# A decoder block on eight cores: the order of work in the quantised layers, and the first weight's load in two pieces

### What does this kernel compute?

```python
x = layernorm(x + L0_attn_ref(x, Wq, Wk, Wv, Wo, rms_w))          # x: (4, 512, 512) f32
x = layernorm(x + L0_xattn_ref(x, fside (4,512,512), ctx (4,512,256)))
x = layernorm(x + L0_ffn_ref(x, gate_up_packed, gate_up_scales, down_packed, down_scales))

def L0_attn_ref(x, ...):      # 16 heads of 32, decaying linear attention in chunks of 128 tokens
    q, k, v = x @ Wq, x @ Wk, x @ Wv;  q, k = rotary(q), rotary(k)
    per chunk: scores = (q @ k.T) * decay_mask;  out = scores @ v + (q * decay) @ kv
               kv = r**128 * kv + (k * decay).T @ v
    return rms_norm(out, rms_w) @ Wo

def smooth_quant_linear(x, w):                 # the quantised layer
    s = sqrt(max|x| per feature / max|w| per feature)
    xs, ws = x / s, w * s
    x_scale, w_scale = max|xs| per row / 127, max|ws| per row / 127
    return round(xs / x_scale) @ round(ws / w_scale).T * x_scale * w_scale.T

def L0_xattn_ref(x, guw, dw):                  # per batch element; two quantised layers
    gate, up = split(smooth_quant_linear(x, guw));  a = silu(gate) * up
    return smooth_quant_linear(a, dw)

def L0_ffn_ref(x, ...):                        # fp4 weights with scales per 128 inputs, 1408 hidden
    h = silu(x @ Wg.T) * (x @ Wu.T);  y = h @ Wd.T
    return y / rms(y)
```

### What does the change do?

- The eight quantised chunks come in the order w0 w1 x0 x1 w2 w3 x2 x3 (before: w0 x0 w1 x1 w2 w3 x2 x3). All four token chunks are scaled on GpSimd; before, chunk 3 was scaled on VectorE. VectorE rounds the last chunk (before: ScalarE), and ScalarE makes its copy out of PSUM (before: VectorE).
- On TensorE the turnings `xq2` and `xq3` stand ahead of `gu0` and `gu1`; before, they stood between `gu1` and `gu2`, and between `gu2` and `gu3`. ScalarE copies `w_scale` out before `chunk_out(4)`.
- The load of `wq` is issued as two loads of half the size, and ScalarE waits for the second only at its third piece.
- The last chunk's sum of squares goes through two GpSimd additions and one small matmul instead of four, behind `output_lo(3)`. `x1_root(3)` stands ahead of a `dn` copy. The features of `x_max` 2 are turned behind those of `w_max` 2 and 3.
- Three `dn` tiles move behind the second quantised layer's matmuls (place 6), from places 4 and 5. Matmuls with no use (`keep_clock`) are added ahead of the turnings `a_max` and of `a_row`.
- The second layer norm is done for both token chunks on VectorE; before, ScalarE normalised chunk 0. TensorE turns chunk 0 as soon as it is there.

The hunk that only edits the list of semaphores and one tile's allocation is cut.

```diff
--- before.py
+++ after.py
@@ -98,8 +98,7 @@
            "a_max0": 2, "a_max1": 4, "a_max2": 6, "a_max3": 7, "a_row": 3, "vs0": 5, "vs1": 0, "v_scale": 1, "aq": 2, "vq1": 4, "vq0": 6,
            "ey0": 2, "ey1": 3, "x2T0": 4, "x2T1": 5, "x2T2": 6, "x2T3": 7, "out0": 2, "out1": 3}
 
-QUANTISED = [("w", 0), ("x", 0), ("w", 1), ("x", 1), ("w", 2), ("w", 3), ("x", 2), ("x", 3)]
-OUT_ON_VECTOR = (5, 7)
+QUANTISED = [("w", 0), ("w", 1), ("x", 0), ("x", 1), ("w", 2), ("w", 3), ("x", 2), ("x", 3)]
 for _n, (_of, _c) in enumerate(QUANTISED):
     BANK_OF[f"{_of}q{_c}"] = (2, 4, 6, 7)[_n % 4]
 
@@ -108,7 +107,7 @@
 BESIDE = {}
 for _place, _count in (
         [(("late", 0), 1)]
-        + [(("expert", 0), 2), (("expert", 1), 2), (("expert", 2), 1), (("expert", 3), 1), (("expert", 4), 2), (("expert", 5), 2)]):
+        + [(("expert", 0), 2), (("expert", 1), 2), (("expert", 2), 1), (("expert", 3), 1), (("expert", 4), 1), (("expert", 6), 3)]):
     BESIDE[_place] = [_tiles.pop(0) for _ in range(_count)]
 assert not _tiles
 BESIDE["expert", 0] += [("v_max", 0), ("v_max", 1)]
@@ -188,8 +187,8 @@
     yield from scores(2)
     yield from several(("kv", 2), ("v", 3), ("attn", 2), ("qT", 3), ("kT", 3), ("y", 2))
     yield from scores(3)
-    yield from several(("ss", 2), ("x_max", 1), ("w_max", 0), ("attn", 3), ("w_max", 1), ("y", 3), ("ss", 3), ("x_max", 2),
-                       ("w_max", 2), ("w_max", 3))
+    yield from several(("ss", 2), ("x_max", 1), ("w_max", 0), ("attn", 3), ("w_max", 1), ("y", 3), ("ss", 3), ("w_max", 2),
+                       ("w_max", 3), ("x_max", 2))
     yield from at("late", 0)
     yield from at("expert", 0)
     yield MAX_BANKS["x_max", NC - 1], ("x_max", NC - 1)
@@ -201,7 +200,7 @@
     yield from at("expert", 2)
     yield from expert("x_row", "ws0", "ws1", "ws2", "ws3")
     yield from expert(*(f"{of}q{c}" for of, c in QUANTISED[:6]))
-    yield from expert("w_scale", "gu0", "gu1", "xq2", "gu2", "xq3", "gu3")
+    yield from expert("w_scale", "xq2", "gu0", "xq3", "gu1", "gu2", "gu3")
     yield from expert(*(f"a_max{c}" for c in range(NC)))
     yield from at("expert", 3)
     yield from at("expert", 4)
...
@@ -363,7 +362,9 @@
     decays = TABLE["q_decay"][0]
 
     def load_weight(p, weight):
-        sp.dma_start(m["raw"][:, p], weight).then_inc(s[f"w{'qkv'[p]}_in"], 16)
+        for half in range(2 if p == 0 else 1):
+            ks = slice(half * 2, half * 2 + 2) if p == 0 else slice(0, NK)
+            sp.dma_start(m["raw"][:, p, ks], weight[:, ks]).then_inc(s["wq_in_too" if p == 0 and half else f"w{'qkv'[p]}_in"], 16)
 
     def load_table(lo, hi, loaded):
         sp.dma_start(m["tab"][:, lo:hi], a["table"][:, lo:hi]).then_inc(s[loaded], 16)
@@ -437,6 +438,8 @@
     def weight_hi(p):
         act.wait_ge(s[f"w{'qkv'[p]}_in"], 16)
         for k in range(NK):
+            if p == 0 and k == 2:
+                act.wait_ge(s["wq_in_too"], 16)
             nc.scalar.activation(m["wqkv_hi"][:, p, k, :], m["raw"][:, p, k, :], ACT.Copy).then_inc(s["w_hi"], 1)
 
     def output_weight_hi():
@@ -545,8 +548,8 @@
     rms_root(3)
     weights_out(2)
     weights_out(3)
+    x1_root(3)
     beside("late", 0)
-    x1_root(3)
     beside("expert", 0)
 
 
@@ -586,18 +589,18 @@
     nc.scalar.activation(m["x_row"][:, :], bank("x_row", 0)[:, :], ACT.Copy).then_inc(drain("x_row", 0), 1)
     load_table(ACT.Silu)
     round_chunk(0)
-    round_chunk(2)
+    round_chunk(1)
     chunk_out(0)
     chunk_out(1)
     chunk_out(2)
     round_chunk(4)
     round_chunk(5)
     chunk_out(3)
-    chunk_out(4)
-    round_chunk(7)
     wait_full(act, "w_scale", 0)
     nc.scalar.activation(m["w_scale_row"][:, :], bank("w_scale", 0)[:, :], ACT.Copy).then_inc(drain("w_scale", 0), 1)
+    chunk_out(4)
     chunk_out(6)
+    chunk_out(7)
     for c in range(NC):
         wait_drained(act, f"gu{c}", 0)
         nc.scalar.activation(act_s[:, c, 0:HALF], act_s[:, c, 0:HALF], ACT.Silu).then_inc(s["h_silu_done"], 1)
@@ -605,7 +608,6 @@
     beside("expert", 3)
     smooth_root(1)
     beside("expert", 4)
-    beside("expert", 5)
     act.wait_ge(s["a_row_inv_done"], 1)
     for c in range(NO):
         to_integers(m["a_own"][:, c, :], m["a_own"][:, c, :], m["a_rows"][:, 2, c:c + 1]).then_inc(s["a_rounded"], 1)
@@ -621,10 +623,6 @@
     for c in range(NO):
         act.wait_ge(s["x2_var_done"], c + 1)
         nc.scalar.activation(m["f_small"][:, 2, c:c + 1], m["mv"][:, c, 1:2], ACT.Sqrt, bias=eps).then_inc(s["x2_root_done"], 1)
-    act.wait_ge(s["x2_shift_done"], 1)
-    nc.scalar.activation(m["x2p"][:, 0, :].rearrange("p (k r n) -> p k n r", k=NK, r=4),
-                         m["x1_own"][:, 0, :].rearrange("p (k n r) -> p k n r", k=NK, r=4), ACT.Identity,
-                         bias=m["x2_shift"][:, 0:1], scale=m["ln"][:, 1, 0:1]).then_inc(s["x2p_first"], 1)
     beside("expert", 7)
     load_table(ACT.Silu)
 
@@ -768,6 +766,7 @@
     scale_columns()
     add_squares(2)
     column_ratios()
+    add_squares(3)
 
 
     pool.wait_ge(s["own_half_set"], 1)
@@ -787,7 +786,8 @@
     scaled_tokens(0)
     scaled_tokens(1)
     scaled_tokens(2)
-    round_tokens(1)
+    round_tokens(2)
+    scaled_tokens(3)
     round_tokens(3)
     round_tokens(6)
 
@@ -1050,7 +1050,7 @@
             wait_full(dve, f"ws{c}", 0)
             src = bank(f"ws{c}", 0)[:, :]
         else:
-            dve.wait_ge(*((s["x_scaled"], c + 1) if c < NC - 1 else (s["last_x_scaled"], 1)))
+            dve.wait_ge(s["x_scaled"], c + 1)
             src = act_s[:, c, :]
         row_max(src, m["rows"], slice(at, at + 1)).then_inc(s["max_done"], 1)
 
@@ -1093,38 +1093,29 @@
     wait_drained(dve, "x_max", NC - 1)
     smoothing_ratio(0)
     smoothing(0)
-    chunk_max(0)
-    chunk_max(1)
-    pair_scales(0)
-    chunk_max(2)
-    wait_drained(dve, "x_row", 0)
-    nc.vector.tensor_tensor(act_s[:, 3, :], xb[:, 3, :], m["x_row"][:, :], ALU.mult).then_inc(s["last_x_scaled"], 1)
-    chunk_max(3)
-    pair_scales(1)
-    chunk_max(4)
-    chunk_max(5)
-    pair_scales(2)
-    chunk_max(6)
-    chunk_max(7)
-    pair_scales(3)
+    for n in range(NC):
+        chunk_max(2 * n)
+        chunk_max(2 * n + 1)
+        pair_scales(n)
+    dve.wait_ge(s["row_inv_done"], NC)
+    rounded(act_s[:, 3, :], m["rows"][:, 2, 7:8]).then_inc(s["rounded"], 1)
+    chunk_out(5)
     feature_max("v_max", 0)
-    chunk_out(5)
     feature_max("v_max", 1)
     weights_max(1)
     weights_floor(1)
     weights_inverse(1)
-    chunk_out(7)
     wait_drained(dve, "w_scale", 0)
     scaled_hidden(0)
     scaled_hidden(1)
     scaled_hidden(2)
     scaled_hidden(3)
     inner_max(0)
-    inner_max(1)
 
     dve.wait_ge(s["h_silu_done"], NC)
     nc.vector.tensor_tensor(act_s[:, NC - 1, 0:HALF], act_s[:, NC - 1, 0:HALF], act_s[:, NC - 1, HALF:E], ALU.mult)\
         .then_inc(s["last_a_done"], 1)
+    inner_max(1)
     inner_max(2)
     inner_max(3)
     wait_drained(dve, "a_max3", 0)
@@ -1175,18 +1166,13 @@
     then_wait(nc.vector.tensor_tensor(x1_own[:, 0, :], own_x1[:, 0, :], act_s[:, 0, :], ALU.add))
     x2_variance(0)
     dve.wait_ge(s["x2_sum_done"], 1)
-    then_wait(nc.vector.bn_stats(stats[:, 1, :], x1_own[:, 1, :]))
-    dve.wait_ge(s["x2_root_done"], 1)
-    then_wait(nc.vector.reciprocal(m["ln"][:, 1, 0:1], m["f_small"][:, 2, 0:1]))
-    nc.vector.scalar_tensor_tensor(m["x2_shift"][:, 0:1], mv[:, 0, 0:1], -1.0, m["ln"][:, 1, 0:1], ALU.mult, ALU.mult)\
-        .then_inc(s["x2_shift_done"], 1)
-    then_wait(nc.vector.bn_aggr(mv[:, 1, :], stats[:, 1, :]))
-    dve.sem_inc(s["x2_var_done"], 1)
-    dve.wait_ge(s["x2_root_done"], 2)
-    then_wait(nc.vector.reciprocal(m["ln"][:, 1, 1:2], m["f_small"][:, 2, 1:2]))
-    nc.vector.tensor_scalar(m["x2p"][:, 1, :].rearrange("p (k r n) -> p k n r", k=NK, r=4),
-                            x1_own[:, 1, :].rearrange("p (k n r) -> p k n r", k=NK, r=4), mv[:, 1, 0:1],
-                            m["ln"][:, 1, 1:2], ALU.subtract, ALU.mult).then_inc(s["x2p_done"], 1)
+    x2_variance(1)
+    for c in range(NO):
+        dve.wait_ge(s["x2_root_done"], c + 1)
+        then_wait(nc.vector.reciprocal(m["ln"][:, 1, c:c + 1], m["f_small"][:, 2, c:c + 1]))
+        nc.vector.tensor_scalar(m["x2p"][:, c, :].rearrange("p (k r n) -> p k n r", k=NK, r=4),
+                                x1_own[:, c, :].rearrange("p (k n r) -> p k n r", k=NK, r=4), mv[:, c, 0:1],
+                                m["ln"][:, 1, c:c + 1], ALU.subtract, ALU.mult).then_inc(s["x2p_done"], 1)
 
 
     for k in range(NK):
@@ -1450,14 +1436,8 @@
 
     def sum_of_squares(n):
         filled = start_use(pe, "ss", n)
-        if n < NC - 1:
-            pe.wait_ge(s["squares_added"], n + 1)
-            nc.tensor.matmul(bank("ss", n)[:, 0:1], m["sq_sum"][:, :], ones[:, 0:1], start=True, stop=True).then_inc(filled, 1)
-        else:
-            wait_drained(pe, "attn", n)
-            for g in range(NG):
```

(29 more changed lines are left out.)

### What did one profiled run look like?

One profiled execution on the slowest core, in us unless ns is written; L12 is line 12 of the kernel. 1 busy time (PEld: TensorE's weight loads), 2 busy tenths in 40 slices (PEclk: granted clock), 3 DMA queues, 4 the chain that ended last, 5 costly groups with the idle time before them and its releaser, 6 DMA issues.

```text
span 174.8 us, 3279 instructions; the slowest of 8 cores (170.7 to 174.8 us)
## 1 busy us (share of the span) xinstructions
PE 137.9 (79%) x1211; PEld 107.8 (62%) x1211; DVE 128.9 (74%) x257; ACT 92.0 (53%) x194; POOL 55.8 (32%) x73
## 2 busy tenths in 40 slices
PE   0149999799999999989858576697469999999800
PEld 0137888678877886867747343264157688889600
DVE  0048089794989999996786963984847899988663
ACT  3066247615112402514666661748096988787942
POOL 1000099948835791350008410400300232331000
PEclk9999999999999999999999999999956999999975
DMA  6899999400089009700000000000000000000003
GB/s 98 196 318 316 404 303 302 187 5 4 0 157 162 18 4 187 146 2 0 4 0 0 0 4 0 0 2 0 0 0 4 0 4 0 0 0 6 0 0 120
DMA packets 13935, 12.90 MB, mean 74 GB/s; under 512 B 12128, under 2 KB 12128, under 8 KB 13152
## 3 DMA queue, kind: packets, MB, share of 16 engines
q1 hardware_dynamic: 13920, 12.70, 28.1%
HBM read 9.29 MB, written 0.52 MB: 56 GB/s over the span
## 4 chain that ended last, share of the span: by engine, by line
PE 44%; DVE 23%; DMA 12%; ACT 11%; issue 4%; POOL 4%; SPq 0%; DVEq 0%; POOLq 0%
PE scores L1668 8%; DMA raw<-in_wq 6%; DMA gu<-values 6%; PE ps L1652 5%; DVE values L862 2%; PE ps L1668 2%; PE ps L1331 2%; PE ps L1328 2%; PE ps L1324 2%; PE ps L1525 2%; PE scores L1324 2%; PE scores L1328 2%; PE scores L1331 2%; DVE masked L919 1%; ACT dn L463 1%
## 5 line engine op out<-in xcount | busy, mean ns | idle before, releaser
L705 POOL TENSOR_TENSOR rot<-qk,tab 128x256 f32<-128x256 f32 x16 | 15.3, 976 | 26.5 <-ACT qk L457 26.3
L804 POOL TENSOR_TENSOR h_lo<-h,h_hi 128x256 fp32r<-128x256 f32 x10 | 7.6, 774 | 29.0 <-DVE h_hi L1220 29.0
L643 ACT ACTIVATE scores<-scores,ratio_cols 128x256 f32<-128x256 f32 x36 | 14.6, 453 | 3.6 <-PE scores L1668 3.4
L1668 PE MATMUL scores<-x2T_hi,gu 128*128 128x256 f16 x64 | 16.4, 293 | 0.0
L1668 PE MATMUL scores<-x2T_lo,gu 128*128 128x256 f16 x64 | 16.2, 290 | 0.0
L826 DVE TENSOR_TENSOR wqkv_lo<-raw,wqkv_hi 128x512 fp32r<-128x512 f32 x12 | 9.0, 806 | 5.9 <-ACT wqkv_hi L440 5.9
L1228 DVE TENSOR_TENSOR ps<-ps,ratio_cols 128x512 f32<-128x512 f32 x16 | 10.7, 692 | 0.5 <-PE ps L1652 0.4
L919 DVE TENSOR_TENSOR masked<-scores,mask 128x512 f32<-128x512 f32 x16 | 9.9, 682 | 0.8 <-PE scores L1401 0.8
L1343 PE MATMUL ps<-wqkv_hi,xT_hi 128*128 128x512 f32 x24 | 10.0, 416 | 0.0
L1652 PE MATMUL ps<-h_hi,dn 128*128 128x256 f32 x40 | 9.7, 322 | 0.4
L1343 PE MATMUL ps<-wqkv_lo,xT_hi 128*128 128x512 f32 x24 | 9.4, 392 | 0.0
(11 more groups left out here) (256 smaller groups left out, 411.8 us busy)
## 6 DMA issues: line engine op xcount, KB each, us to landing
xb<-in_x SPq DMA_DIRECT2D x2, 512.0 KB, 11.4
raw<-in_wq SPq DMA_DIRECT2D x1, 1024.0 KB, 10.4
raw<-in_wk SPq DMA_DIRECT2D x1, 1024.0 KB, 12.9
raw<-in_wv SPq DMA_DIRECT2D x1, 1024.0 KB, 15.9
wo_raw<-in_wo SPq DMA_DIRECT2D x1, 1024.0 KB, 16.6
mask<-in_masks SPq DMA_DIRECT2D x1, 1024.0 KB, 19.8
w<-in_w SPq DMA_DIRECT2D x1, 1024.0 KB, 19.0
gu_words<-in_gu_words SPq DMA_DIRECT2D x1, 704.0 KB, 21.7
```

The source lines that it names most:

```text
L643: nc.scalar.activation(part, part, ACT.Copy, scale=ratio(k * GU_TILES + it + (NI if kind == "up" else 0)))\
L705: nc.gpsimd.tensor_tensor(m["rot"][:, i], heads, turn, ALU.mult).then_inc(s["rot_parts"], 1)
L804: nc.gpsimd.tensor_tensor(m["h_lo"][:, it % 4, :], m["h"][:, it % 3, :], m["h_hi"][:, it % 4, :].bitcast(F32), ALU.subtract).then_inc(s["h ...
L1668: step = nc.tensor.matmul(bank(kind, it, k)[:, 0:OWN], gu[:, (it if kind == "gate" else NI + it) * NK + k, 0:2 * P:2], part[:, k, :], star ...
```

### What were the times without the change?

| what | value |
|---|---|
| median of 3 runs | 175.54 us (174.13 to 176.49) |
| the profiled execution: device time | 176.62 us |
| the profiled execution: span of its slowest core (core 7) | 174.8 us |
| spans of the eight cores | 170.7 to 174.8 us |
| busy share of the span: PE, DVE, ACT, POOL | 79%, 74%, 53%, 32% |
| shares of the chain that ended last: PE, DVE, DMA, ACT, POOL | 44%, 23%, 12%, 11%, 4% |
| granted TensorE clock in the slices 30 and 31 of 40 (about 127 to 135 us) | 0.5 and 0.6; in slices 1 to 29 it is 0.9 or more |

### What was predicted before the run?

It took no engine to be full in the changed stages, with the chain of waits setting the time; -0.9, -3.0, -0.5, -0.8 and -0.8 us summed to -6.0 us, giving 169.5 us (range 166.5 to 172.8).

### Faster or slower?

New time over old: 0.969, so faster.

| what | before | changed |
|---|---|---|
| median time, four executions each | 175.75 us (174.13 to 176.49) | 170.45 us (from 169.56) |
| ratio, 95% interval | | 0.969 (0.962 to 0.977) |
| the profiled execution: device time / span of its slowest core | 176.62 / 174.8 us (core 7) | 169.56 / 167.5 us (core 2) |
| mean of the eight cores' spans | 172.5 us | 166.1 us |

One of the changed kernel's four executions took 181.51 us, with a lower granted clock on two cores; the median counts it and the ratio does not. The changed kernel came again later beside the last experiment: 170.02 us, ratio 0.968 (0.963 to 0.973).

The account below looks back on a forecast made before the run.

Parts of the forecast that it names:

- the 0.8 us forecast for the clock: Ahead of the feed-forward layers: TensorE's idle time shrinks to about 2 us, so the clock may hold, -0.8 us.
- the 0.8 us for the layer norm: Second layer norm: chunk 0 is turned on TensorE while chunk 1 is normalised, -0.8 us.
- Its 3.0 us: First quantised layer: early turnings, four matmuls almost back to back, gu0 at 103.0, last scaling done at 108.1, -3.0 us.
- strongest way to the other side: Token chunks delayed, GpSimd slowed, clock falling in a new gap, longer ScalarE queue: near 176.5 us; within 2% had 0.16.
- Start, 0.9 us forecast: Kernel start: with half the first weight awaited, ScalarE's 0.98 us wait goes and TensorE moves with it, about -0.9 us.
- dn tiles behind the matmuls, 0.5 us forecast: Second quantised layer: two dn copies (1.09 us) ahead of ScalarE's rounding go behind the matmuls, -0.5 us.
- What was said to cancel: The rest: sum of squares over GpSimd, one token chunk more on GpSimd, an earlier root; together about no change.

Follow-up runs that it names:

- the last experiment: 13 more matmuls of no use put in TensorE's idle gaps, against the changed kernel: 169.10 us, ratio 0.963 (0.960 to 0.967).

### Why was the prediction right, and where its terms were off?

It forecast 169.5 us (166.5 to 172.8), 6.0 us down from 175.5; measured were 170.45 us, 5.3 us down from 175.75, ratio 0.969 (0.962 to 0.977).

The number came near partly by luck. Of the 0.8 us forecast for the clock 0.23 came, and of the 0.8 us for the layer norm 0.49; a fall of the clock that the sum did not have cost about 0.66 us in the mean core. Two parts that it held at nothing brought 0.77 and 0.5 us and made up for most of that.

**The main cause: two turnings (transpositions on TensorE) of token chunks moved ahead of the first quantised layer's matmuls, gu0 to gu3.** Put into the kernel before alone, they took it from 176.14 to 172.96 us, ratio 0.983 (0.978 to 0.988): by the ratios 3.0 of the 5.4 us. Before, TensorE ran gu0, gu1, then a turning, waited for the copy, gu2, a turning, waited for the copy, gu3. Each rung of that ladder was 1.04 us of matmul, 0.43 us more to the turning's results, and 0.6 to 0.7 us of copy (kernel before, core 7):

```profile
106.30 1.04 PE L1586 MATMUL scores<-q2T,q1T 128*128 128x512 bf16 x4 [0.69 <-ACT q1T L575]
...
107.17 0.60 PE L1525 MATMUL ps<-ident_ones,act_s 128*128 128x128 f32 x4
107.81 0.69 DVE L1066 TENSOR_SCALAR q1T<-ps 128x512 bf16<-128x512 f32 x1 [3.85 <-PE ps L1525]
108.41 0.74 DVE L1076 SCALAR_TENSOR_TENSOR act_s<-scores,rows,w_scale_row 128x512 f32<-128x512 f32 x1
...
108.56 1.04 PE L1586 MATMUL scores<-q2T,q1T 128*128 128x512 bf16 x4 [0.79 <-DVE q1T L1066]
```

From gu0 to the last scaling 7.85 us became 4.84 (median of the cores). With only the turnings put back between the matmuls in the changed kernel, it took 172.4 us, 1.9 more by the ratios, and the stage 7.00 us. The move of the last copy from VectorE to ScalarE is, by the timelines, worth 0.85 us with the turnings between and nothing with them ahead, where VectorE holds its first scaling a little and then never waits; that reconciles the 3.0 and the 1.9 us.

The prediction read this from two idle times behind which nothing but that order stood, and gave it 3.0 us: the mechanism is right. Its 3.0 us were a stage of 5.1 us and gu0 0.3 us earlier. The stage came shorter than that, and gu0, counted from the turning of the tokens' row of scales, came 0.3 us earlier (11.9 against 12.2) only where the clock did not fall; in the mean core it came 0.42 us later. So of its strongest way to the other side the delayed token chunks did not come, and the clock's fall in a new gap did.

**Start, 0.9 us forecast.** The step "ScalarE's wait for the first weight goes, and TensorE moves with it" failed as stated: the mean wait over the cores fell from 1.11 to 0.69 us. The first projection came 0.84 us earlier (10.61 to 9.77, means of 24 and 40 cores' timelines), but 0.38 us of that is x itself coming earlier, which can be chance since x arrives between 4.4 and 8.2 us from core to core; 0.46 us is left for the split. The times show nothing of it: with the first weight loaded as one again the changed kernel took 170.81 us, ratio 0.970 against 0.969.

**dn tiles behind the matmuls, 0.5 us forecast.** The size was right: with the dn tiles moved back, from the last scaling to the second layer's first matmul it is 10.50 us against 10.04, so 0.46 us. The reason, ScalarE's late rounding, fits the kernel before: there, at full clock, the step from the turning of the inner product's scales to that of the rounded product took 4.87 us against 4.52, and TensorE waited for ScalarE's rounding. In the run with the tiles moved back the same 0.46 us came mainly by another way: clock matmuls stood behind a dn turning that waited for a bank, and held up the turning of the scales by 0.38 us. The time of that run, 170.64 us, shows no difference.

**Layer norm, 0.8 us forecast.** It brought 0.49 us (from the second layer's first matmul to the first gate matmul 8.48 to 7.99). Chunk 0 is indeed turned while chunk 1 is normalised, but VectorE now does both, the first only behind the statistics of the second:

```profile
120.60 0.75 DVE L1173 TENSOR_SCALAR x2p<-x_own,mv,ln 128x512 f32<-128x512 f32 x1
...
121.41 0.66 PE L1614 MATMUL ps<-ident_ones,x2p 128*128 128x128 f32 x4 [2.45 <-DVE x2p L1173]
121.41 0.78 DVE L1173 TENSOR_SCALAR x2p<-x_own,mv,ln 128x512 f32<-128x512 f32 x1
...
122.24 0.66 PE L1614 MATMUL ps<-ident_ones,x2p 128*128 128x128 f32 x4 [0.18 <-DVE x2p L1173]
```

(Changed kernel, core 2.) Only 0.66 us of turning is left behind the second x2p (the normalised chunk), but before, ScalarE had worked on one chunk beside VectorE. The 1.97 us that the prediction took for both turnings were also at half clock in the main: the granted clock of core 7 was 0.50 from 128 to 132 us. This part was not tried by itself.

**The clock, 0.8 us forecast: this step failed.** The prediction let the clock hold over the gap ahead of the feed-forward layers because the gap would shrink from 4.11 to about 2 us. It shrank to 2.45 us, and the clock held in two of eight cores. The stage from the first gate matmul to the first rounded hidden values took 6.48 us in those two and 7.33 to 7.86 us in the others; its mean fell by only 0.23 us. A second fall that cost time appeared ahead of gu0, where the sum had none, in four of eight cores (13.0 to 13.4 us for that stage against 11.9), behind new idle times of TensorE in the reordered chunks. The mean of that stage was 12.59 us, and 11.93 us with the gaps filled. Thirteen more matmuls of no use in the gaps removed both falls in all eight cores of the trace and took the kernel from 170.02 to 169.10 us. By windows of 4 us on core 0 the granted clock was 0.57 and 0.62 there, a mix of half (1.2 GHz) and full (2.4 GHz), and 1.00 with the gaps filled. The Trainium skill ("TensorE: Matmul & The Clock Gate", Part 1) says that "the default state is throttled, and activity releases the throttle"; the trace of core 0 agrees: one chunk's four transposes took 0.66 us ahead of an idle time of 1.26 us and 1.07 us behind it. On core 4 they took 0.66 us behind the same idle time, so the gap alone does not decide it.

**What was said to cancel did not.** The last squares over GpSimd, the root ahead of a dn copy and the turning of x_max behind w_max brought 0.77 us together (14.31 to 13.54, the same in every core). None of the three was tried alone; the timelines divide them so. From the start of `o_hi`, the last chunk's attention output, to the residual's addition it is 4.34 us against 4.69, as GpSimd's two additions (0.73 and 0.46 us) run beside TensorE's output matmuls; from there to the root it is 1.73 us against 2.25, as the root no longer stands behind a dn copy. The kernel before (core 7), then the changed one (core 2):

```profile
79.54 0.60 ACT L480 ACTIVATE o_hi<-ps 128x512 fp32r<-128x512 f32 x1 [1.07 <-PE ps L1432]
...
82.13 0.95 PE L1459 MATMUL ps<-ident_ones,sq 128*128 128x1 f32 x8
...
84.23 0.75 DVE L876 SCALAR_TENSOR_TENSOR xb<-ps,rms,xb 128x512 f32<-128x512 f32 x1 [0.66 <-PE ps L1448]
...
86.01 0.61 ACT L463 ACTIVATE dn<-ps 128x512 fp32r<-128x512 f32 x1
86.48 0.31 ACT L470 ACTIVATE ln<-mv,biases 128x1 f32<-128x1 f32 x1
```

```profile
76.38 0.60 ACT L483 ACTIVATE o_hi<-ps 128x512 fp32r<-128x512 f32 x1 [1.07 <-PE ps L1418]
...
78.41 0.73 POOL L720 TENSOR_TENSOR sq_half<-sq 128x256 f32<-128x256 f32 x1 [4.75 <-ACT sq L487]
...
79.22 0.46 POOL L722 TENSOR_TENSOR sq_sum<-sq_half 128x128 f32<-128x128 f32 x1
...
79.88 0.31 PE L1440 MATMUL ps<-ident_ones,sq_sum 128*128 128x1 f32 x2
...
80.72 0.75 DVE L876 SCALAR_TENSOR_TENSOR xb<-ps,rms,xb 128x512 f32<-128x512 f32 x1
...
82.45 0.29 ACT L473 ACTIVATE ln<-mv,biases 128x1 f32<-128x1 f32 x1 [0.65 <-DVE mv L882]
```

Another 0.5 us came in the second quantised layer. Before, the step from the turning of the inner product's scales to that of the rounded product took 4.87 us in three cores and 5.33 to 5.86 in five. In core 0, which took 5.86, the granted clock from 112 to 120 us was 0.84; in the three fast ones it was 1.00. In the changed kernel it is 4.52 us in every core. With the dn tiles moved back it stayed at 4.54 us in all eight, so they are not the reason. The clock fell there in 7 of the 16 cores of the two traces without the added clock matmuls (5 in the kernel before, 2 with the turnings moved alone) and in none of the 48 of the six traces with them. That makes the added matmuls the likely cause, but the two groups differ in other parts as well, and they were not tried by themselves.

### What carries over to other kernels?

Where small products alternate with the turning and copying of their own operands, look for idle time ahead of each matmul that ends with a copy, and issue the turnings of later operands ahead of the first matmul. Here that cost no time: gu0 came 12.2 us after the turning of the tokens' row of scales with it and without. Cut the timelines of all cores at the same instructions; when a stage takes the same to 0.02 us in most cores and a microsecond more in some, look at the granted clock there. Matmuls of no use in the gaps ahead of such a stage are worth a try; here they brought 0.9 us.

### What did the runs show of the hardware?

Cores that run the same stream with the same idle times can differ in clock. These are windows and one turning of the changed kernel, core 4 and then core 0, whose PE work up to 94 us is alike in count and gaps:

```profile
90.00:94.00 4.00, 1.97 (x12) 1.00 0.00 0
94.00:98.00 4.00, 2.94 (x21) 1.00 0.00 0
...
94.18 0.66 PE L1505 MATMUL ps<-ident_ones,act_s 128*128 128x128 f32 x4 [1.26 <-POOL act_s L782]
```

```profile
90.00:94.00 4.00, 1.97 (x12) 1.00 0.00 0
94.00:98.00 4.00, 3.82 (x20) 0.57 0.00 0
...
94.18 1.07 PE L1505 MATMUL ps<-ident_ones,act_s 128*128 128x128 f32 x4 [1.26 <-POOL act_s L782]
```

Core 4 kept its clock, core 0 lost it and paid 13.38 - 11.87 = 1.5 us (11.87 us is what the stage takes where the clock holds and all matmuls are recorded). Over the five traces with the changed order and unfilled gaps, 14 of 40 cores lost it here, and 38 of 40 in the feed-forward stage. The Trainium skill ("TensorE: Matmul & The Clock Gate", Part 1) calls the number of slow matmuls with which one kernel starts "run-variable"; in this trace the cores of one execution differ too, in the middle of the kernel. What decides which core loses its clock stays open. With the gaps filled the times also spread less: 168.89 to 169.32 us in six executions, against 169.10 to 171.45 in six of the changed kernel beside them.
